# Local attention of a transformer stack: the products P V with 64 rows of keys, and O transposed on TensorE

**Profiler page.** The page is one execution under the profiler, slowest core; times in us unless marked ns, Lnnn a source line. Parts: engine busy times, 40 slices in busy tenths (PEclk is TensorE's granted clock), DMA queues, the critical chain, the costliest instruction groups (busy, mean ns, idle before and its releaser), DMA issues. The chain is left out here.

```text
span 4465.1 us, 195370 instructions
## 1 busy us (share of the span) xinstructions
PE 4085.3 (91%) x89528; PEld 2450.9 (55%) x89528; DVE 3289.0 (74%) x4385; ACT 2340.3 (52%) x3044; POOL 2496.9 (56%) x2036
## 2 busy tenths in 40 slices
PE   6887899999999999999678877999999999999997
PEld 2322666666666666666333335666666666666664
DVE  7997678777777877788454436777787777777774
ACT  6885455555555555555234443455555555555553
POOL 0002677776777767776200006677676776767673
PEclk8999899999999999999789998999999999999998
DMA  0001111111112112111000011112112111111110
GB/s 19 1 1 45 44 53 35 53 46 46 52 31 60 42 42 59 33 32 32 12 1 1 1 36 41 53 33 60 42 39 55 40 50 47 43 52 38 32 36 21
DMA packets 92028, 162.87 MB, mean 36 GB/s; under 512 B 33997, under 2 KB 55241, under 8 KB 91209
## 3 DMA queue, kind: packets, MB, share of 16 engines
q1 hardware_dynamic: 91208, 150.36, 12.4%
HBM read 48.61 MB, written 1.05 MB: 11 GB/s over the span
## 5 line engine op out<-in xcount | busy, mean ns | idle before, releaser
L1102 PEld LDWEIGHTS banks<-f_P_T,f_V_previous 32*64 32x64 f32 x24576 | 482.9, 131 | 509.6 <-issue 486.9
L1102 PE MATMUL banks<-f_P_T,f_V 32*64 32x32 f32 x24576 | 578.5, 223 | 35.7 <-issue 34.8
L1102 PE MATMUL banks<-f_P_T,f_V_previous 32*64 32x32 f32 x24576 | 570.0, 227 | 28.1 <-issue 24.6
L1072 PE MATMUL banks<-f_wqkv,H 128*128 128x512 f32 x1152 | 568.4, 617 | 17.0 <-DVE f_rope_bk L1395 9.5
L1341 POOL TENSOR_TENSOR f_q_rotated<-f_rope_aq,f_rope_bq 128x1024 f32<-128x1024 f32 x192 | 454.6, 2368 | 231.4 <-DVE f_rope_bq L1395 231.0
L1072 PE MATMUL banks<-f_wqkv,G 128*128 128x512 f32 x1152 | 554.0, 603 | 0.6
L1392 DVE TENSOR_TENSOR f_rope_aq<-banks,f_rope 128x1024 f32<-128x1024 f32 x192 | 235.2, 1225 | 429.6 <-ACT f_sqq L1254 415.0
L1341 POOL TENSOR_TENSOR f_k_rotated<-f_rope_ak,f_rope_bk 128x1024 f32<-128x1024 f32 x192 | 451.9, 2354 | 165.9 <-DVE f_rope_bk L1395 165.8
L1328 POOL MEMSET f_kT<- 128x256 f32 x2 | 0.6, 312 | 838.7 <-POOLq L514 460.8
L1102 PEld LDWEIGHTS banks<-f_P_T,f_V 32*64 32x64 f32 x24576 | 440.6, 133 | 41.7 <-issue 40.5
L1126 PE MATMUL banks<-f_O_T,f_wo 128*128 128x128 f32 x3072 | 437.6, 289 | 4.9 <-issue 4.9
(11 more groups left out here) (204 smaller groups left out, 8489.5 us busy)
## 6 DMA issues: line engine op xcount, KB each, us to landing
f_V_previous<-f_V SPq DMA_DIRECT2D x192, 384.0 KB, 3.6
f_V_previous<-f_V SPq DMA_DIRECT2D x192, 128.0 KB, 2.3
f_wqkv<-in_L_ffn_Wqkv SPq DMA_DIRECT2D x48, 384.0 KB, 4.1
f_rope<-in_rope SPq DMA_DIRECT2D x24, 512.0 KB, 5.2
f_wo<-in_L_ffn_Wo SPq DMA_DIRECT2D x12, 512.0 KB, 5.2
f_w<-in_L_ffn_W SPq DMA_DIRECT2D x12, 341.0 KB
f_w<-in_L_ffn_W SPq DMA_DIRECT2D x24, 64.0 KB
xin<-in_L_attn_a_x SPq DMA_DIRECT2D x2, 512.0 KB, 5.0
```

The costliest lines, as they stand in the source:

```text
L1072: mm = nc.tensor.matmul(ps[:, o * BLK:(o + 1) * BLK], xs, w[:, c * INNER + o * BLK:c * INNER + (o + 1) * BLK], start=True, stop=True)
L1102: mm = nc.tensor.matmul(banks[i * DH:(i + 1) * DH, g * BLK + k * W:g * BLK + (k + 1) * W], of[n % 3][r, h * DH:(h + 1) * DH], PT[n % 2][r, ...
```

**Timings so far.**

| | before |
|---|---|
| time, median of 3 runs | 4463.43 us (4456.26 to 4473.81) |
| the profiled execution's own time | 4466.84 us |
| its span in the profile | 4465.1 us |
| TensorE (PE) busy with matmuls | 4085.3 us, 91% |
| its weight loads (PEld) | 2450.9 us, 55% |
| VectorE (DVE) | 3289.0 us, 74% |
| ScalarE (ACT) | 2340.3 us, 52% |
| GpSimd (POOL) | 2496.9 us, 56% |
| granted clock of TensorE | 0.972 of full speed |
| DMA, hardware queue 1 | 150.36 MB, 12.4% of 16 engines' span |

**Computes.**

```python
def attn_layer(x, Wqkv, qs, ksc, Wo):
    q, k, v = jnp.split(x @ Wqkv, 3, -1)          # 3 x 1024 columns, 16 heads of 64
    q = l2norm(q) * qs
    k = l2norm(k) * ksc
    # rotary products with per-position tables follow for q and k
    out = local_attention(q, k, v)
    return out.reshape(b, n, INNER) @ Wo

def local_attention(q, k, v):                     # w = 32
    bk2, bv2 = (look(bk), look(bv))               # previous window and own window: 64 keys
    sim = jnp.einsum('bhwie,bhwje->bhwij', bq, bk2) * QK_SCALE
    sim = jnp.where(mask, -jnp.finfo(sim.dtype).max, sim)
    return jnp.einsum('bhwij,bhwje->bhwie', jax.nn.softmax(sim, -1), bv2)

def ffn_layer(x, g, bln, W1, b1, W2, b2):
    xn = (x - mu) / jnp.sqrt(var + 1e-05) * g + bln
    a, gate = jnp.split(xn @ W1 + b1, 2, -1)
    return a * jax.nn.gelu(gate, approximate=False) @ W2 + b2

for i in range(DEPTH):                            # 6
    x = attn_layer(shift_tokens(x), ...) + x
    x = ffn_layer(shift_tokens(x), ...) + x
```

**Modification.** P V is computed for one tile in one piece of 64 matmuls: the weights are 64 rows of keys by 32 queries of P, the moving data 64 columns of V, and each matmul yields 32 queries by 64 columns of O in PQ. So that a window's previous and own keys stand in 64 adjacent rows, 8 DMA transfers a tile rearrange the transposed P into a new buffer F (`P_T_paired`), and E is stored with the side (previous or own window) as its outer index. O then has queries in its rows: ScalarE copies it from PQ to SBUF, TensorE transposes it with 8 transposes into PK, and ScalarE copies it from there as OT. The products and all that follows them run one slot later; V has four buffers in place of three, and the layer norm ahead of a stack takes its small tiles from the memory of O. The feed-forward pieces keep their order but each starts one slot later (the second argument of `feed` is one more everywhere; not all of those lines are shown).

```diff
-LAG = 13
...
-        V = [sb(f"V{u}", [P, INNER]) for u in range(3)]
+        V = [sb(f"V{u}", [P, INNER]) for u in range(4)]
...
-        PT = [sb(f"P_T{u}", [P, 2 * HEADS, W]) for u in range(2)]
-        OT = [sb(f"O_T{u}", [P, NG, HP, W]) for u in range(2)]
+        PT = sb("P_T", [P, 2, HEADS * W])
+        F = [sb(f"P_T_paired{u}", [P, 2, HEADS * W]) for u in range(2)]
+        O = sb("O", [P, INNER])
+        OT = [sb(f"O_T{u}", [P, 2, HP // 2, P]) for u in range(2)]
...
+        pair_in = [sig(f"P_T_paired_in{u}", 16 * 8) for u in range(2)]
+        o_cp, o_tr = sig("o_copied"), sig("o_transposed")
...
+        carved = [0]
+
+        def carve(name, shape):
+
+            n, c = shape[-1] * (shape[1] if len(shape) == 3 else 1), carved[0]
+            carved[0] = c + n
+            return O[:, c:c + n].rearrange("p (t k) -> p t k", t=shape[1]) if len(shape) == 3 else O[:, c:c + n]
...
-            nc, m, ("ln1", "ln3")[call], sb, lambda t: E[t // TPB][:, t % TPB * P:(t % TPB + 1) * P], True)
+            nc, m, ("ln1", "ln3")[call], carve, lambda t: E[t // TPB][:, t % TPB * P:(t % TPB + 1) * P], True)
...
+        def by_side(e):
+
+            return e[:].rearrange("p (b h w) -> p b h w", b=2, h=HEADS)
...
-            for s in range(SLOTS):
+            for s in range(SLOTS + 2):
                 n = tile(s)
-
+                if live(s - 2):
+                    sp.wait_ge(ppt.sem, ppt.at(n - 2))
+                    sp.wait_ge(o_mm.sem, o_mm.past(n - 4))
+                    for a in range(0, P, 2 * W):
+                        for t in range(2):
+                            for b in range(2):
+                                sp.dma_start(F[n % 2][a + b * W:a + (b + 1) * W, t, :],
+                                             PT[a + t * W:a + (t + 1) * W, b, :]).then_inc(pair_in[n % 2].sem, 16)
+                if not live(s):
+                    continue
                 sp.wait_ge(v_ev.sem, v_ev.at(n))
-                sp.wait_ge(o_mm.sem, o_mm.past(n - 2))
-                sp.dma_start(Vp[n % 3][0:W, :], V[(n - 1) % 3][P - W:P, :]).then_inc(vp_in[n % 3].sem, 16)
-                sp.dma_start(Vp[n % 3][W:P, :], V[n % 3][0:P - W, :]).then_inc(vp_in[n % 3].sem, 16)
+                sp.wait_ge(o_mm.sem, o_mm.past(n - 3))
+                sp.dma_start(Vp[n % 3][0:W, :], V[(n - 1) % 4][P - W:P, :]).then_inc(vp_in[n % 3].sem, 16)
+                sp.dma_start(Vp[n % 3][W:P, :], V[n % 4][0:P - W, :]).then_inc(vp_in[n % 3].sem, 16)
...
-            def values(n, k0, k1):
-
-                for k in range(k0, k1):
-                    for now, of in ((0, Vp), (1, V)):
-                        for i in range(2):
-                            h = 2 * k + i
-                            for g in range(NG):
-                                r = slice(g * W, (g + 1) * W)
+            def values(n):
+
+                for j in range(HEADS // 2):
+                    for a in range(2):
+                        r = slice(a * 2 * W, (a + 1) * 2 * W)
+                        for t, of in ((0, Vp), (1, V)):
+                            for hh in range(2):
+                                h = hh * (HEADS // 2) + j
+                                c = (h % 2) * HP + h // 2
+                                g = 2 * hh + t
                                 mm = nc.tensor.matmul(
-                                    banks[i * DH:(i + 1) * DH, g * BLK + k * W:g * BLK + (k + 1) * W],
-                                    of[n % 3][r, h * DH:(h + 1) * DH], PT[n % 2][r, (i * HP + k) * 2 + now, :],
-                                    start=now == 0, stop=now == 1)
-                if k1 == HP:
-                    mm.then_inc(o_mm.sem, 1)
+                                    PQ[g * W:(g + 1) * W, a * BLK + j * DH:a * BLK + (j + 1) * DH],
+                                    F[n % 2][r, t, c * W:(c + 1) * W], of[n % len(of)][r, h * DH:(h + 1) * DH],
+                                    start=True, stop=True)
+                mm.then_inc(o_mm.sem, 1)
...
                                  start=True, stop=True).then_inc(sem, 1)
-            def out_part(s, k0, k1):
+            def out(s):
                 n = tile(s)
-                if k0 == 0:
-                    if (s - 3) % LAYER == 0:
-                        pe.wait_ge(wo_in.sem, wo_in.at(call * DEPTH + layer(s - 3)))
-                    if not live(s - 1):
-                        pe.wait_ge(g_add.sem, g_add.at(n - 4))
-                    pe.wait_ge(o_ev.sem, o_ev.at(n - 3))
-                for k in range(k0, k1):
-                    mm = nc.tensor.matmul(bank(4, P), wo[layer(s - 3) % 2][:, k, :], OT[(n - 3) % 2][:, :, k, :],
+                if (s - 4) % LAYER == 0:
+                    pe.wait_ge(wo_in.sem, wo_in.at(call * DEPTH + layer(s - 4)))
+                if not live(s - 1):
+                    pe.wait_ge(g_add.sem, g_add.past(n - 5))
+                pe.wait_ge(o_ev.sem, o_ev.at(n - 4))
+                for k in range(HP):
+                    hh, m2 = divmod(k, HP // 2)
+                    mm = nc.tensor.matmul(bank(4, P), wo[layer(s - 4) % 2][:, k, :],
+                                          OT[n % 2][:, :, m2, hh * 2 * W:(hh + 1) * 2 * W],
                                           start=k == 0, stop=k == HP - 1)
-                if k1 == HP:
-                    mm.then_inc(y_mm.sem, 1)
+                mm.then_inc(y_mm.sem, 1)
...
-                    pe.wait_ge(o_ev.sem, o_ev.past(n - 3))
+                    pe.wait_ge(o_cp.sem, o_cp.past(n - 4))
                     pe.wait_ge(sqd.sem, sqd.past(n - 1))
                     pe.wait_ge(rot.sem, rot.past(n - 1))
                     project(s, 0, PQ).then_inc(q_mm.sem, 1)
...
                     pe.wait_ge(nrm.sem, nrm.at(n - 1, 1))
-                    pe.wait_ge(g_add.sem, g_add.past(n - 4))
+                    pe.wait_ge(g_add.sem, g_add.past(n - 5))
...
                 if live(s):
+                    pe.wait_ge(o_ev.sem, o_ev.past(n - 4))
                     project(s, 1, PK).then_inc(k_mm.sem, 1)
                 if live(s - 1):
                     scores(n - 1, (s - 1) % TPB)
@@ -1216,35 +1243,38 @@
                         pe.wait_ge(ln_done, 2 * B)
                     pe.wait_ge(kT_ev.sem, kT_ev.past(n - 1))
                     project(s, 2, PV_F).then_inc(v_mm.sem, 1)
-                if live(s - 2):
+                if live(s - 3):
...
                     if live(s):
-                        pe.wait_ge(sqd.sem, sqd.at(n))
-                        pe.wait_ge(rot.sem, rot.at(n))
+                        pe.wait_ge(sqd.sem, sqd.at(n, 1))
+                        pe.wait_ge(rot.sem, rot.at(n, 3))
                     else:
-                        pe.wait_ge(o_ev.sem, o_ev.at(n - 3))
-                    pe.wait_ge(ppt.sem, ppt.at(n - 2))
-                    pe.wait_ge(vp_in[(n - 2) % 3].sem, vp_in[(n - 2) % 3].at((n - 2) // 3))
-                    pe.wait_ge(v_ev.sem, v_ev.at(n - 2))
-                    values(n - 2, 0, 2)
+                        pe.wait_ge(o_cp.sem, o_cp.past(n - 4))
+                    pe.wait_ge(pair_in[(n - 3) % 2].sem, pair_in[(n - 3) % 2].at((n - 3) // 2))
+                    pe.wait_ge(vp_in[n % 3].sem, vp_in[n % 3].at((n - 3) // 3))
+                    pe.wait_ge(v_ev.sem, v_ev.at(n - 3))
+                    values(n - 3)
                 if live(s):
                     pe.wait_ge(v_ev.sem, v_ev.at(n))
                 elif live(s - 1):
                     pe.wait_ge(kT_ev.sem, kT_ev.at(n - 1))
                 feed_first(s)
-                if live(s - 2):
-                    values(n - 2, 2, 4)
                 feed_second(s)
-                if live(s - 2):
-                    values(n - 2, 4, 6)
                 feed_third(s)
-                if live(s - 3) and s % TB != 1:
-                    out_part(s, 0, HP // 2)
-                if live(s - 2):
-                    values(n - 2, 6, 8)
+                if live(s - 4):
+                    out(s)
                 feed_fourth(s)
                 if live(s - 3):
-                    out_part(s, HP // 2 if s % TB != 1 else 0, HP)
+
+                    if live(s):
+                        pe.wait_ge(sqd.sem, sqd.at(n))
+                        pe.wait_ge(rot.sem, rot.at(n))
+                    else:
+                        pe.wait_ge(o_ev.sem, o_ev.past(n - 4))
+                    pe.wait_ge(o_cp.sem, o_cp.at(n - 3))
+                    for k in range(HP):
+                        mm = nc.tensor.transpose(PK[:, k * P:(k + 1) * P], O[:, k * P:(k + 1) * P], ident[:])
+                    mm.then_inc(o_tr.sem, 1)
         @block.scalar
...
+                if live(s - 4):
+                    act.wait_ge(o_tr.sem, o_tr.at(n - 4))
+                    act.wait_ge(y_mm.sem, y_mm.past(n - 6))
+                    nc.scalar.activation(OT[n % 2][:].rearrange("p a k t -> p (a k t)"), PK, ACT.Copy)\
+                        .then_inc(o_ev.sem, 1)
...
                 if live(s):
```

(70 more changed lines are left out.)

6 lines of the change are left out of this document (4 added, 2 removed).

**Forecast.** TensorE was taken to set the pace, with a second path close behind; a mean slot 0.9 us shorter over 192 slots saves 175 us, draining gives back about 10, hence 4300 us, range 4240 to 4385.

**Outcome.** Run time went down by 2.2%.

| | before | after |
|---|---|---|
| time, median | 4460.92 us | 4362.51 us (4358.84 to 4369.59) |
| ratio to before | | 0.9775 (0.9762 to 0.9788) |
| span of the profiled execution | 4465.1 us | 4363.3 us |
| TensorE busy | 4085.3 us, 91% | 3866.2 us, 89% |
| ScalarE busy | 2340.3 us, 52% | 2534.1 us, 58% |

The kernel became 98 us faster, 2.25%; 4300 us was forecast, and the time lies inside the range. From the first to the last slot's square of q the two stacks took 3387.1 us before and 3274.5 us after, 112.6 us less in 190 slots, so a mean slot of 17.23 us in place of 17.83. Draining, from there to VectorE's last addition of each stack, took 9.9 us more in both stacks together, and all that lies outside the stacks 0.9 us more. That accounts for the difference of the spans, 101.8 us.

A forecast was written before the change was run, and what follows sets the result against it.

The forecast's parts named there:

- TensorE's saving: On TensorE, cheaper P V products remove 2.10 us a slot, transposes of O add about 0.9 net: balance 1.2 us.
- The saving does not all arrive: A second path close behind TensorE lets a mean slot gain only 0.9 us of the 1.2 us.
- The length of that path: From the transposes of k to the end of the last normalisation, 16.87 us; shortest slot about 16.7 to 16.9 us.
- The drain: At the end of each stack, one more draining slot gives back about 10 us.
- The parts called harmless: Copy of O fits ScalarE's idle time; rearranged P keeps runs of 32; P's eight transfers have over a slot.
- The way to the slower side: Second path grows over 1.2 us (copy of O, slower VectorE operations): slot 18.2 us, time 4535 us; chance of slower 0.06.

**Why the prediction was right, and which term was too small.**

**TensorE's saving: right, a little low.** The forecast took P V from 3.59 to 1.49 us a tile by the row of the scores, which have the same form, added about 0.9 us for the transposes of O, and got 1.2 us a slot. The profile after has 1.71 us for P V, 0.22 more than forecast, and 1.04 us for the transposes with their overlap. With half of the two normalisations of q and k left out of both kernels, which frees TensorE of most of its waiting, the kernels took 4440.62 and 4183.74 us: 257 us over 192 slots, 1.34 us a slot. In these two kernels TensorE idles 0.4 us a slot each, so the difference is busy time. From the start of one instruction to that of the next, P V fell from 3.71 to 1.72 us a slot and the transposes of O added 0.87, which is 1.1 us and close to the forecast. The output projection, now in one piece, fell from 2.04 to 1.79 us and the feed-forward products from 2.83 to 2.48, 0.6 us together, which was not forecast; the projections of q, k and v, the mask products and the scores, with waits in them, took 0.37 us of it back. That the sum comes so close to 1.2 is in part luck.

**The saving does not all arrive: right, and it is the main cause of the size of the result.** The forecast named a second path: transposes of k, projection of k, its square and rotation, maximum and shift of the scores, sums of squares, seeds, Newton step, both normalisations, and then the next slot's transposes of k. It crosses four engines and none of them is full on it. The main cause of the measured 98 us is that this loop, 17.05 us long, sets the slot after the change. Of TensorE's 1.34 us a slot, 0.6 arrived (17.83 to 17.23 us); in the kernel after, TensorE idles 0.87 us a slot ahead of the transposes of q and k, where it had idled for 0.1 us in 1300 us. The proof is the run in which GpSimd normalised half of q and k: it changes nothing on TensorE and took 179 us off the new kernel, but only 16 us off the old one. Taking 7 of the 8 new transposes off TensorE brought nothing: that kernel took 4393.34 us, not less than 4362.51. The forecast expected one of four slots to lie near the loop's length before and gain little. Its commonest length did stay, 17.07 and then 17.05 us, but before the change TensorE's work was just as long there: with the loop shortened, it stayed at 17.08.

**The length of that path: the term that was mis-sized.** The forecast read 16.87 us from the transposes of k to the end of the last normalisation, took 16.7 to 16.9 us for the shortest slot, and put the mean at 16.95. The loop is 17.05 us long and the mean of the intervals 17.24, and 0.29 us by 192 slots is 56 of the 62.5 us by which the forecast was too low. Of the 0.29 us, 0.10 is the loop's length and 0.15 the one slot of four that takes 17.66 us. Three things were missed:

- The 16.87 us ran from the start of one step to the end of the last. TensorE began the next transposes of k 0.14 us after that end (1036.03 to 1036.17), and the square of k came 2.82 us behind the transposes in place of 2.79. A loop's length needs every handover, the closing one too.
- In one slot of four one small instruction of GpSimd is slow. It lies inside the loop, and it was slow before too, where the path had room for it (before and after in turn):

```profile
1070.80 0.57 POOL L1349 TENSOR_TENSOR f_inverse_norm<-f_rsqrt_tmp,f_rsqrt_seed 128x32 f32<-128x32 f32 x1
```

```profile
1274.48 0.57 POOL L1382 TENSOR_TENSOR f_inverse_norm<-f_rsqrt_tmp,f_rsqrt_seed 128x32 f32<-128x32 f32 x1
```

  It took 0.57 to 0.66 us in 44 of 192 slots of either kernel, and 0.25 in all others. The 44 are exactly those in which it runs beside this instruction of VectorE, which reads two tiles in SBUF (kernel after):

```profile
1274.25 0.69 DVE L1501 SCALAR_TENSOR_TENSOR f_xn<-f_x_centered,f_ln_g_ln_b_b,f_var_then_rstd 128x512 f32<-128x512 f32 x1
```

  The Trainium skill, "GPSIMD Engine Reference", section "Key points", says that GpSimd shares its SBUF interfaces with VectorE and contends with VectorE's instructions that have two SBUF inputs; the 0.57 against 0.25 us agrees with that. Beside VectorE's other instructions, which read PSUM or one large tile in SBUF, it kept its 0.25 us. No run here moved the instruction away from its neighbour.

- In the same slot the rotation of k starts 0.3 us late (1.46 us behind the square in the mean, in place of 1.16). The likely reason is part of the change: the copy of O transposed now stands first in ScalarE's slot. In the fourth kind of slot it comes behind two feed-forward instructions that wait for VectorE's last work, and pushes the square of q back. With it the rotation of q and the transpose of P move back, and VectorE does these ahead of the rotation of k. ScalarE in the kernel after:

```profile
1119.36 0.63 ACT L1342 ACTIVATE f_x_squared<-f_var_then_rstd 128x512 f32<-128x512 f32 x1 [2.72 <-DVE f_var_then_rstd L1494]
1120.02 0.63 ACT L1344 ACTIVATE f_var_seed<-f_x_squared 128x512 f32<-128x512 f32 x1
1120.56 1.00 ACT L1294 ACTIVATE f_O_T<-banks 128x1024 f32<-128x1024 f32 x1
1121.46 1.01 ACT L1284 ACTIVATE f_sqq<-banks 128x1024 f32<-128x1024 f32 x1
```

  ScalarE has no idle time in these lines after the first, and the projection of q had ended at 1120.51. That the copy is what shifts the rotation is read from this order; it wasn't tried alone.

**The drain: right.** About 10 us for one more draining slot in each stack was forecast, and 9.9 us was measured.

**The parts called harmless: right.** VectorE's shift into the new layout took 1.22 us and its sum 1.21, as before; GpSimd's normalisation of P 1.92 us against 1.91. The 100.8 MB more of transfers ended no wait that the profile shows between 600 and 1900 us.

**The way to the slower side did not come true.** It needed a loop 1.2 us longer. The copy of O ahead of the exponential did fit: in three of four kinds of slot the seeds came 11.29 us behind the transposes of k, where it had been 11.26.

**What to carry to other kernels.**

When work is taken off the engine that sets the pace, find the longest loop through the other engines first: pick one instruction, follow what it needs back to itself one slot earlier, and add all handovers. No slot can be shorter, so the gain ends there. Add up that loop for every kind of slot, since a coincidence that cost nothing while the loop had room now counts in full. To see which of the two limits holds, cut an instruction that lies in the loop but not on the busy engine: here half of two normalisations on GpSimd was worth 16 us in one kernel and 179 us in the other. And expect another loop behind the first: in the kernel with those halves left out, leaving out 7 of the 8 transposes of O as well, 0.76 us a slot, brought 26 us more and not 146, since in three of four slots TensorE then waited for VectorE's last addition.

**What the runs showed of the hardware that was not expected.**

Taking work off TensorE made the kernel slower. With 7 of 8 transposes of O left out, the time rose from 4362.51 to 4393.34 us while the loop's commonest length stayed at 17.05 us; from the first to the last square of q of the two stacks the granted clock stood at its lower level, 1.2 GHz, for 123 us in place of 55, and in slots 18 to 91 of each stack there were 12 such stretches in place of one. An interval with one of them took 18.7 us in place of 17.05. In one, the projection of k took 2.99 us in place of 1.88; TensorE had waited 1.03 and 0.79 us just before the clock fell. The Trainium skill, "TensorE: Matmul & The Clock Gate", section "What's actually happening", describes a gate that halves the clock when the engine has been less busy; this trace agrees in direction, with those numbers. Here, then, more idle time on TensorE was not free, since the loop that sets the slot passes through TensorE.
